# When GpSimd forms the scan's input in a Mamba and mixture-of-experts layer: the product with B released by VectorE's product with C, and scatters moved between steps

**Profiler page.** How to read it: one execution, slowest core, us unless ns; L and a number is a source line. 1 busy time by engine, 2 the same in 40 slices (tenths; PEclk the granted TensorE clock), 3 DMA queues, 4 the chain that set the end, 5 groups by cost and what they waited for, 6 DMA issues and landing times. The chain is left out here.

```text
span 1962.9 us, 25470 instructions
## 1 busy us (share of the span) xinstructions
PE 1342.7 (68%) x5905; PEld 924.9 (47%) x5906; DVE 1612.2 (82%) x2863; ACT 807.7 (41%) x1660; POOL 1169.8 (60%) x782
## 2 busy tenths in 40 slices
PE   4557657647566764855656576655579999999792
PEld 2234434424433442543444344444357777777551
DVE  3799999999999999999999999986435555555597
ACT  2736536524534642553464363321123333333232
POOL 0535635637846863873785587574635555555598
PEclk8767679668677876867777685765789999999997
DMA  6102002102301300320230031012965555555576
GB/s 217 64 12 70 27 11 70 39 18 83 99 1 65 108 29 28 103 69 11 80 109 0 35 118 36 24 59 84 379 192 168 163 166 167 162 164 165 209 271 212
DMA packets 114361, 200.48 MB, mean 102 GB/s; under 512 B 17379, under 2 KB 76517, under 8 KB 114277
## 3 DMA queue, kind: packets, MB, share of 16 engines
q1 hardware_dynamic: 93252, 133.41, 22.2%
q0 software_dynamic: 21024, 66.09, 9.4%
HBM read 124.73 MB, written 74.71 MB: 102 GB/s over the span
## 5 line engine op out<-in xcount | busy, mean ns | idle before, releaser
L844 POOL TENSOR_TENSOR dbu<-dtu,bb 128x1024 f32<-128x1024 f32 x256 | 612.3, 2394 | 426.9 <-DVE h L933 425.0
L933 DVE TENSOR_TENSOR_SCAN h<-da_ps,carry,dbu 128x512 f32<-128x512 f32 x512 | 626.7, 1264 | 23.9 <-ACT da_ps L784 22.5
L685 PE MATMUL y_ps<-identity,hc 128*128 128x128 f32 x2048 | 368.3, 339 | 350.8 <-DVE hc L942 350.6
L685 PEld LDWEIGHTS y_ps<-identity,hc 128*128 128x128 f32 x2048 | 301.8, 175 | 517.0 <-DVE hc L942 470.4
L784 ACT ACTIVATE da_ps<-dt,a_neg 128x512 f32<-128x512 f32 x512 | 348.8, 681 | 330.2 <-DVE h L933 328.7
L1367 POOL DMA_INDIRECT results<-g,place x224 | 214.8, 959 | 204.1 <-issue 123.4
L942 DVE TENSOR_TENSOR hc<-h,cb_ps 128x1024 f32<-128x1024 f32 x256 | 306.9, 1199 | 1.2 <-DVE masks L489 0.6
L375 POOL DMA_INDIRECT expert_rows<-x,rows_at x192 | 192.4, 1002 | 78.3 <-issue 43.1
L1263 PE MATMUL ps<-wgu,gT 128*128 x896 | 233.7, 384 | 0.8 <-DVE gT L1482 0.8
L1482 DVE TENSOR_TENSOR gT<-xr,ps 128x128 f32<-128x128 f32 x224 | 64.3, 287 | 124.8 <-ACT xr L1325 122.5
L1263 PEld LDWEIGHTS ps<-wgu,gT 128*128 128x128 f32 x896 | 153.7, 192 | 13.5 <-issue 1.2
(11 more groups left out here) (157 smaller groups left out, 1866.9 us busy)
## 6 DMA issues: line engine op xcount, KB each, us to landing
xg<-expert_rows SPq DMA_DIRECT2D x224, 160.0 KB
bb<-b_rows SPq DMA_DIRECT2D x128, 256.0 KB, 3.3
wgu<-results SPq DMA_DIRECT2D x32, 768.0 KB, 5.0
wgu<-guT_d SPq DMA_DIRECT2D x8, 1024.0 KB
expert_rows<-pads POOLq DMA_DIRECT2D x2, 2560.0 KB
xT<-xT_d SPq DMA_DIRECT2D x8, 512.0 KB, 3.6
xr<-x_d SPq DMA_DIRECT2D x8, 512.0 KB, 4.6
x_rows<-x SPq DMA_DIRECT2D x8, 512.0 KB
```

The costliest lines, as they stand in the source:

```text
L685: mm = pe.matmul(y_ps[:, t, m * P:(m + 1) * P], hc[:, s % 2, m, t * P:(t + 1) * P], ident[:], is_transpose=True, start=(s % NST == 0 and m ...
L844: pool.tensor_tensor(dbu[:, s % 2], dtu[:, MH * half:MH * (half + 1), :], bb[:, n, :].unsqueeze(1).to_broadcast([P, MH, CH]), ALU.mult).th ...
L933: ve.tensor_tensor_scan(h[:, s % HR, m, :], da_ps[:, m, :], dbu[:, s % 2, m, :], carry[:, n, m0 + m:m0 + m + 1], ALU.mult, ALU.add).then_i ...
```

**Starting point.**

| what | value |
|---|---|
| busy over the whole span | PE 1342.7, DVE 1612.2, ACT 807.7, POOL 1169.8 us |
| from 100 to 1340 us (chunks of the scan) | DVE 1192.0, POOL 770.5, PE 787.4, ACT 565.6 of 1240 us |
| DVE idle before scans (L933), whole span | 23.9 us, nearly all until ACT's `da_ps` |
| DVE product with C, L942 | median 1194 ns, longest 1222 |
| DVE scan, L933 | 1246 / 1260 / 1285 ns (shortest, median, longest) |
| POOL product with B, L844 | 2332 / 2362 / 2806 ns |
| from 1360 us on (experts) | 602.9 us, PE busy 491.8 |

**Task.**

```python
# attention part, x is 1 x 4096 x 256
xz = x @ W_in.T;  x_in, z = split(xz)                 # 512 + 512 channels
xc = silu(causal depthwise convolution, 4 taps, of x_in)
dt = softplus(xc @ W_dt.T + b_dt)
Bm, Cm = xc @ W_B.T, xc @ W_C.T                       # 16 states
A = -exp(A_log)
h_t = exp(dt_t * A) * h_{t-1} + dt_t * B_t * xc_t     # for each channel and state
y_t = sum over states of h_t * C_t                    # no term with D
x1 = layernorm(x + (y * silu(z)) @ W_out.T)
# feed-forward part: softmax router, top 6 of 32 experts (gate, up, down of 128) and a shared expert
out = layernorm(x1 + sum over the chosen experts of weight * expert(x1) + shared(x1))
```

**Patch.** The product with B for step s waits for `hc_done` of step s-3 in place of the scans of step s-2. VectorE issues that product with C after the scans and tasks of step s-2, just ahead of the scans of s-1. In chunk 0 the wait of step 2 stays a wait for scans. The product dt·x for the next chunk (`times_u`) comes after the last product with B of a chunk and waits for the layernorm of the chunk before; the one of the second half comes after the product of step 2, where it came after that of step 1. The 24 scatters of a chunk lie in other steps.

```diff
-SCATTERS = {13: 3, 14: 1, 15: 1, 16: 1, 17: 1, 18: 4, 19: 1, 20: 1, 21: 1, 22: 1, 23: 1, 24: 1, 25: 1, 27: 2,
-            28: 1, 29: 3}
+SCATTERS = {12: 1, 13: 2, 14: 2, 15: 1, 16: 1, 17: 4, 18: 2, 19: 1, 20: 1, 21: 1, 22: 1, 23: 1, 24: 1, 25: 1, 26: 1,
+            28: 3}
 ...
-                wait(pool, scan_done, MH * (SW * c + s - 1))
+
+
+                if isinstance(c, int) and c == 0 and s == 2:
+                    pool.wait_ge(scan_done, MH)
+                else:
+                    wait(pool, hc_done, SW * c + s - 2)
                 pool.tensor_tensor(dbu[:, s % 2], dtu[:, MH * half:MH * (half + 1), :],
 ...
                 for s in range(SW):
+                    times_b(c, s)
+                    if s == 2:
+                        times_u(c, par, 1)
                     if ahead and s == SW - 1:
+                        if behind:
+
+                            pool.wait_ge(after.x1_done, TS * c)
                         times_u(c + 1, 1 - par, 0)
-                    times_b(c, s)
-                    if s == 1:
-                        times_u(c, par, 1)
                     for u in tasks(POOL_STEPS, s, *when):
                         after.pool_task(pool, u, *chunk_of(u, c, par))
```

**Estimate beforehand.** The prediction took VectorE to bound the scan stage, with part of its busy time lost to GpSimd's product. From 1962 us it took 102 us saved and added 22 us taken back: 1882 us, between 1862 and 1912.

**Effect.** Change in run time: -5.1%.

The changed kernel takes 1863.35 us (median of 4, 1859.91 to 1863.7) against 1963.28 us for the kernel before (median of 4): ratio 0.9485, 95% interval 0.9472 to 0.9498. It is 99.9 us faster. The profiled execution has a span of 1861.5 us, 101.4 less than before, and VectorE's busy time over the span fell from 1612.2 to 1509.2 us, by 103.0. The expert stage did not move: in both kernels VectorE is busy for about 350.6 us behind the last chunk. The stretch from the first scan to the end of the last product with C took 1289.9 us and now takes 1190.6.

A forecast was written before the change was run, and what follows sets the result against it.

The forecast's parts named there:

- The bottleneck: Scan stage: VectorE sets the time, busy for 1192 of 1240 us, part of that busy time being no work.
- What is held up: Tasks on VectorE: instructions reading only SBUF are held up by GpSimd's product; those reading PSUM too are not.
- The scans hide the product: Scan steps: each product starts with the scans, its 2.37 us fit into their 2.45, and tasks follow undisturbed.
- The gross saving: VectorE's seven instruction groups return to their short forms: together about 102 us, of which SiLU 30 us.
- The convolution: VectorE's convolution instructions in the scan stage: at most 22 us saved, less overlap about 19.
- What is taken back: Scan stage: products ending inside tasks, waits for a product with B and waits for decays return 22 us.
- Products that end inside a task: About six steps a chunk: a product ends 0.1 to 0.3 us into the first task, some 10 us in all.
- Waits for a product with B: Product dt·x after the layernorm, a product with B behind it: VectorE waits about 1 us a chunk, 7 us.
- Waits for the decays: Scan stage: ScalarE's decays come closer behind a faster VectorE, which waits some 5 us for them.
- The slack: One-scatter step: GpSimd takes 3.55 us against VectorE's 3.5, a drift that the product's slack of about 1.1 us holds.
- strongest way to a slower kernel: Stretched scatters use up the slack: VectorE waits 0.5 us in 256 steps, 128 us, about 1988 us; chance of slower 0.05.

**Why the prediction was right.**

**The main cause.** VectorE sets the time of the scan stage, and the kernel gained by no longer letting GpSimd's product with B, which reads two tensors from SBUF, fall on VectorE instructions that take their operands from SBUF only (convolution, SiLU, dt, layernorm, slots and softmax weights of the routing, casts to bf16). In the kernel before, a pair of SiLU instructions took 3.42 us, since the second did not end before GpSimd's product had; in the changed kernel it takes 1.31 us. The seven groups of such instructions lost 100.5 us of busy time together; the profiled span fell by 101.4 us and the measured time by 99.9. With the old wait put back into the changed kernel it took 1937.2 us in place of 1863.4. With the kernel before left as it is, but a GpSimd instruction that only writes in the product's place, it took 1855.8 us and SiLU was never longer than 684 ns.

**The bottleneck: right.** The prediction took VectorE for the engine that sets the time of the scan stage. It was busy there for 1192 of 1240 us, and what it lost in busy time the kernel gained. The expert stage behind it kept its length.

**What is held up: right in what it priced, too wide as a rule.** The prediction said that instructions that read only SBUF are held up by GpSimd's product. The trace of the kernel before has exceptions. The four statistics of the layernorm read one SBUF tensor and run beside a product at their usual length, 1.40 us for four:

```profile
673.94 1.40 DVE L417 BATCH_NORM_STATS2 stats<-xr 128x6 f32<-128x256 f32 x4
673.98 2.36 POOL L844 TENSOR_TENSOR dbu<-dtu,bb 128x1024 f32<-128x1024 f32 x1
```

What was held up had two SBUF tensors as inputs (convolution, SiLU, dt, slots, softmax weights) or was a cast or an arithmetic with scalars from SBUF to SBUF (bf16 parts, layernorm). The Trainium skill, SBUF — State Buffer, section Who interferes with whom, draws the line there: a VectorE instruction with two SBUF inputs contends with a GpSimd instruction that reads SBUF and not with one that only writes; casts and tensor_scalar may enter a mode that uses both port pairs and then contend with either. The runs agree on which are disturbed: SiLU stays at 684 ns at most beside a GpSimd instruction that only writes, while the layernorm instruction reaches 1116 ns.

**The scans hide the product: right.** The prediction said that a product of 2.37 us fits beside two scans and does not slow them. Scans took 1264 ns in the mean before, with about 40 per cent of the products' time on them, and 1267 now, with about 85.

**The gross saving: right, and a little small.** 102 us were put down for the seven groups; 100.5 us net were measured, and 4.4 us of what holds them up is left (below), so some 105 gross. The convolution was sized at 19 us for an overlap that was guessed; it gave 21.8. Two small instructions that were not in the sum, one of the layernorm (L424 before and after) and one cast (L500), became shorter by another 3.4 us.

**What is taken back: oversized.** The prediction took 22 us of the saving back and came to 1882 us. About 8 were measured, and these 14 us are the larger part of its distance of 19 us to the measured time; the rest is the saving just named. Products that end inside a task were put at 10 us: what the groups still take above their short forms is 2.3 (SiLU, 28 x 83 ns), 1.1 (layernorm) and 1.0 us for the others, 4.4 in all. Waits for a product with B were put at 7 us and grew by 5.0. Waits for the decays were put at 5 us more and came to 1.2 less (22.5 to 21.3 us): ScalarE did not fall behind a faster VectorE.

**The slack: right for this table of scatters only.** The prediction held the loss of slack, from 2.5 to 1.1 us, to be harmless, and its strongest way to a slower kernel, 128 us of waits, did not come: VectorE waited 10 times, 6.4 us in all. But it gave the whole saving to the earlier start of the product and looked only at a step with one scatter, and the new places of the scatters carry a third of the gain. With the scatters alone put back into their old steps the kernel took 1896.4 us, 33.1 more: three scatters ahead of a product push it off the scans and onto the dt instructions (a pair took 4.44 us, against 1.29), and four make VectorE wait (17.6 us in all against 6.4). With the new wait alone, and scatters and the product dt·x in their old places, the kernel took 1911.4 us, which is only 53 of the 100 us; dt was then busy for 49.5 us, more than the 26.7 of the kernel before. The place of dt·x by itself is worth about 5 us (1868.6 us with it put back). The three parts work together: the new wait says when a product may start, the scatters ahead of it on GpSimd say when it does.

**What to carry to other kernels.**

Compare the mean of a VectorE instruction with its median and its shortest: a mean of 1745 ns beside a shortest of 657, or 2045 beside 291, is waiting inside busy time, and no table of idle time shows it. Look then at what GpSimd runs in these moments, and put its reads of SBUF beside VectorE instructions that have an operand in PSUM (here scans and products with a PSUM operand), not beside those that read two SBUF tensors. When a wait is moved, move the other work of that queue too: what stands ahead of an instruction in its own queue decides its start as much as its semaphore.

**What the runs showed of the hardware that was not expected.**

- GpSimd's instruction with one tensor and a constant, 128x1024 f32, took 2.77 us, longer than its product of two tensors (2.36 us). Beside it VectorE's product of two SBUF tensors of 128x128 took 0.83 us and ended 1.59 us before it: slowed from 0.29 us, not blocked. Beside GpSimd's product of two tensors the same instruction took 2.03 us, to its end. A SiLU pair took 2.10 us beside the one and 3.42 beside the other. The Trainium skill, SBUF — State Buffer, section SBUF: two separate sides, calls the shared pair an exclusive lock for the whole instruction; what ran beside the product of two tensors agrees with it (2.03 us), and so does a pair of casts beside the instruction with one tensor (2.90 us, to its end). The products of two SBUF tensors beside the instruction with one tensor do not, and the measurement decides. Why it lets them through is open.
- The conflict works both ways: GpSimd's product took 2.63 us beside a SiLU pair and 2.36 elsewhere. In the changed kernel the ten scatters that GpSimd issued beside SiLU took 1.27 to 1.30 us, while those beside scans and products with C took 0.96 to 1.10 us.
